# A language-model tower: eight gathers moved from the setup into the first attention, GpSimd's roots set between gathers, the first turn given one pair, the last outputs transposed ahead of the seventh pair's second features

### What does this kernel compute?

```python
h = take(W.T, x) masked where x == 0                # L0_tok: [16, 512, 64]
n = layernorm(h)
Q, K, V = n @ Wq.T, n @ Wk.T, n @ Wv.T               # L0_attn
scores = Q @ K.T / sqrt(64)                          # per sequence, 512 x 512
h = h + softmax(scores, axis=1) @ V                  # softmax over the queries
h = h + L0_ffn(layernorm(h))                         # router, 8 experts, top 2
h = h + L1_attn(layernorm(h))                        # 8 heads, top-32 sparse softmax
h = h + L1_ffn(layernorm(h))                         # shared and routed layers
```

### Which lines change?

Setup gathers one pair (eight tiles) and not two. In the attention GpSimd issues two gathers of the next pair, then a root, then the remaining gathers, and masks the pair; from turn 1 on, roots stand after two and after six gathers of a pair. VectorE and ScalarE finish all four score blocks of pair 0 before pair 1 is normalised and copied; TensorE transposes pair 1 after the scores of pair 0. In the last turn `second_features` of the sixth pair comes before `apply`, and at the end `tokens_first` of the eighth pair comes before `second_features` of the seventh, with the waits and ScalarE's copies in that order too.

```diff
 setup, POOL
-            for tile in range(4 * T):
+            for tile in range(2 * T):
...
-            pool.wait_ge(gathered, 4 * T * 16)
+            pool.wait_ge(gathered, 2 * T * 16)
 attention0, POOL
             def gather(n, tiles):
-                if n >= 6:
+                if n >= 5:
                     pool.wait_ge(embedded, n - 3)
...
             def embed(n):
-                if n >= 2:
-                    pool.wait_ge(gathered[n % 4], (n + 2) // 4 * 16 * TILES)
+                if n:
+                    pool.wait_ge(gathered[n % 4], (n + 3) // 4 * 16 * TILES)
...
             embed(0)
-            embed(1)
-            reciprocal_root(0, var1, rstd1, 0)
-            reciprocal_root(0, var1, rstd1, 1)
-            gather(2, range(TILES))
-            embed(2)
-            gather(3, range(TILES))
-            for n in range(PAIRS):
+            for n in range(3):
+                gather(n + 1, range(2))
+                reciprocal_root(0, var1, rstd1, n)
+                gather(n + 1, range(2, TILES))
+                embed(n + 1)
+            gather(4, range(2))
+            for n in range(1, PAIRS):
+                if n + 2 < PAIRS:
+                    reciprocal_root(0, var1, rstd1, n + 2)
+                if n + 3 < PAIRS:
+                    gather(n + 3, range(2, 6))
+                reciprocal_root(1, var2, rstd2, n - 1)
+                if n + 3 < PAIRS:
+                    gather(n + 3, range(6, TILES))
+                    embed(n + 3)
                 if n >= 2:
                     save_normed(n - 2)
-                if n + 3 < PAIRS:
-                    embed(n + 3)
                 if n + 4 < PAIRS:
-                    gather(n + 4, range(T))
-                if n + 2 < PAIRS:
-                    reciprocal_root(0, var1, rstd1, n + 2)
-                if n + 4 < PAIRS:
-                    gather(n + 4, range(T, TILES))
-                if n:
-                    reciprocal_root(1, var2, rstd2, n - 1)
+                    gather(n + 4, range(2))
 attention0, DVE
             stats1(0)
             norm1(0)
+            for k in range(T):
+                maxima(0, k)
             stats1(1)
-            maxima(0, 0)
-            maxima(0, 1)
-            for n in range(PAIRS):
+            norm1(1)
+            scale_values(0)
+            maxima(1, 0)
+            maxima(1, 1)
+            stats1(2)
+            for n in range(1, PAIRS):
 attention0, PE
             def tokens_first(n):
                 pe.wait_ge(oT_sb, n + 1)
-                if n == PAIRS - 1:
-                    pe.wait_ge(x2T_sb, 2 * n)
-                elif n >= 2:
+                if n >= 2:
                     pe.wait_ge(x2T_sb, 2 * n - 2)
...
             def second_features(n):
                 pe.wait_ge(x2_ready, n + 1)
-                if n == PAIRS - 2:
+                if n == PAIRS - 1:
                     pe.wait_ge(x2T_sb, 2 * n)
                 else:
-                    pe.wait_ge(h_added, min(n + 2, PAIRS))
+                    pe.wait_ge(h_added, n + 2)
...
             for n in range(PAIRS):
-                if n + 1 < PAIRS:
+                if n and n + 1 < PAIRS:
                     tokens(n + 1)
                 score(n, 2)
                 score(n, 3)
                 if n:
                     tokens_first(n - 1)
+                else:
+                    tokens(1)
+                if n == PAIRS - 1:
+                    second_features(n - 2)
...
                 apply(n)
-                if n >= 2:
+                if 2 <= n < PAIRS - 1:
                     second_features(n - 2)
...
+            tokens_first(PAIRS - 1)
             second_features(PAIRS - 2)
-            tokens_first(PAIRS - 1)
             second_features(PAIRS - 1)
 attention0, ACT
             copy_xT(0)
             copy_mixT(0)
-            for n in range(PAIRS):
+            for k in range(T):
+                weigh(0, k)
+            copy_xT(1)
+            copy_mixT(1)
+            for n in range(1, PAIRS):
...
             copy_x2T(PAIRS - 3)
+            copy_oT(PAIRS - 1)
             copy_x2T(PAIRS - 2)
-            copy_oT(PAIRS - 1)
             copy_x2T(PAIRS - 1)
```

More of the change, by code:

```diff
@@ L410, in _ @@
                     stats1(n + 2)
-                if n:
-                    add_outputs(n - 1)
-                    stats2(n - 1)
+                add_outputs(n - 1)
+                stats2(n - 1)
                 if n + 1 < PAIRS:
@@ L550, in _ @@
                 weigh(n, 1)
-                if n:
-                    copy_oT(n - 1)
+                copy_oT(n - 1)
                 if n + 1 < PAIRS:
```

### What did one profiled run look like?

The page is one execution under the profiler, slowest core; times in us unless marked ns, Lnnn a source line. Parts: engine busy times, 40 slices in busy tenths (PEclk is TensorE's granted clock), DMA queues, the critical chain, the costliest instruction groups (busy, mean ns, idle before and its releaser), DMA issues.

```text
span 2617.6 us, 48377 instructions
## 1 busy us (share of the span) xinstructions
PE 2123.3 (81%) x11818; PEld 1309.1 (50%) x11818; DVE 2320.6 (89%) x8836; ACT 1733.3 (66%) x3285; POOL 1937.9 (74%) x3034
## 2 busy tenths in 40 slices
PE   3673748888888888888888889888888888888886
PEld 1221315555555555555555555555555555555554
DVE  3662969999999999999999999999999999999993
ACT  2342427777777777677777777676777776777773
POOL 6721437887787878787888787878878787878883
PEclk9886869999999999899999999999999999999997
DMA  1000100000000000000000000000000000000000
GB/s 36 16 1 12 21 8 11 11 17 11 20 10 20 8 20 10 20 8 20 10 20 10 13 15 10 20 10 19 8 20 10 20 9 19 10 20 10 20 8 13
DMA packets 58269, 37.54 MB, mean 14 GB/s; under 512 B 37804, under 2 KB 48560, under 8 KB 58129
## 3 DMA queue, kind: packets, MB, share of 16 engines
q1 hardware_dynamic: 55285, 33.53, 5.6%
q0 software_dynamic: 2048, 2.10, 0.4%
q10 hardware_dynamic: 796, 0.58, 0.1%
HBM read 13.91 MB, written 2.10 MB: 6 GB/s over the span
## 4 chain that ended last, share of the span: by engine, by line
DVE 42%; PE 26%; issue 8%; ACT 4%; POOL 3%; SPq 2%; DMA 1%; DVEq 1%; POOLq 0%; ACTq 0%
DVE c_largest L1512 11%; DVE c_left L1510 10%; PE c_ps_o L1063 8%; PE c_ps_s L1044 6%; DVE c_left_lesser L1502 4%; DVE c_greater L1473 4%; DVE c_greater L1504 4%; DVE c_largest L1514 4%; DVE c_greater L1500 4%; PE c_ps_t L1051 3%; ACT c_scores L1230 2%; PE c_ps_f L1088 2%; ACT c_expT L1245 2%; PE c_ps_s L1031 1%; PE c_ps_f L1095 1%
## 5 line engine op out<-in xcount | busy, mean ns | idle before, releaser
L1063 PE MATMUL c_ps_o<-c_expT,c_vals 128*33 128x128 f32 x5120 | 671.3, 279 | 267.7 <-ACT c_expT L1245 263.7
L1063 PEld LDWEIGHTS c_ps_o<-c_expT,c_vals 128*33 128x33 f32 x5120 | 529.2, 112 | 549.5 <-ACT c_expT L1245 509.2
L1434 POOL TENSOR_TENSOR c_masked<-c_scores,c_masked 128x516 f32<-128x516 f32 x512 | 655.4, 1280 | 39.5 <-ACT c_masked L1235 30.5
L1235 ACT ACTIVATE c_masked<-c_scores,c_shift 128x516 f32<-128x516 f32 x512 | 370.8, 724 | 370.4 <-POOL c_shift L1427 366.9
L1044 PE MATMUL c_ps_s<-c_kT,c_qT 128*128 128x512 f32 x1024 | 553.8, 624 | 11.7 <-ACT c_kT L1207 9.2
L1510 DVE MATCH_REPLACE8 c_left<-c_largest,c_left 128x274 f32<-128x274 f32 x1024 | 434.2, 424 | 0.0
L1512 DVE MAX8 c_largest<-c_left 128x8 f32<-128x274 f32 x1024 | 432.2, 422 | 0.0
L1353 POOL TENSOR_TENSOR c_lesser<-c_both,c_greater 128x258 int32<-128x258 int32 x512 | 375.0, 732 | 55.8 <-DVE c_greater L1473 2.4
L1240 ACT ACTIVATE c_masked<-c_masked,c_shift 128x516 f32<-128x516 f32 x512 | 370.7, 724 | 43.9 <-POOL c_masked L1434 43.7
L1230 ACT ACTIVATE c_scores<-c_ps_s 128x512 f32<-128x512 f32 x512 | 300.2, 586 | 137.0 <-PE c_ps_s L1044 137.0
L1245 ACT ACTIVATE c_expT<-c_ps_t 128x640 f32<-128x640 f32 x512 | 357.6, 698 | 19.3 <-PE c_ps_t L1053 19.2
(11 more groups left out here) (181 smaller groups left out, 2816.9 us busy)
## 6 DMA issues: line engine op xcount, KB each, us to landing
c_x_in<-normedT SPq DMA_DIRECT2D x128, 128.0 KB
c_w_routed<-in_w_routed SPq DMA_DIRECT2D x64, 129.0 KB, 2.0
c_w_qk<-w_qk SPq DMA_DIRECT2D x128, 16.2 KB
c_vals<-mem_v SPq DMA_DIRECT2D x128, 0.5 KB
out<-c_result SPq DMA_DIRECT2D x16, 128.0 KB, 2.0
c_w_vm<-w_vm SPq DMA_DIRECT2D x64, 18.3 KB
e_w<-in_w_b SPq DMA_DIRECT2D x32, 32.5 KB, 1.8
hidden<-in_table,token_ids POOLq DMA_INDIRECT x64
```

The costliest lines, as they stand in the source:

```text
L1063: last = nc.tensor.matmul(ps_o[0:HV, j * P:(j + 1) * P], vals[u][:, c, :], expT[j % 2][:, c, :], start=(c == 0), stop=(c == T))
L1235: nc.scalar.activation(masked[j % 2][:, :], scores[u][:, j, :], ACT.Relu, scale=-STEEP, bias=shift[:, j, 1:2]).then_inc(dropped, 1)
L1434: nc.gpsimd.tensor_tensor(masked[j % 2][:, :], scores[u][:, j, :], masked[j % 2][:, :], ALU.subtract) \
```

### How fast was the old version?

| | before |
|---|---|
| time, median of 3 runs | 2624.8 us (2624.76 to 2625.4) |
| profiled execution: time / span | 2619.36 us / 2617.6 us |
| granted TensorE clock, mean | 0.952 |
| busy over the whole span: DVE / PE / POOL / ACT | 89% / 81% / 74% / 66% |
| busy in the first 66 us: DVE / PE / POOL / ACT | 25.61 / 21.68 / 41.58 / 13.37 us |
| first instruction of the first attention | 27.14 us |
| last activation of the first attention | 214.08 us |
| gathers in setup / in the first attention | 16 / 48 |

### What did the forecast say?

GpSimd was taken to pace the first attention's start, VectorE to bound the unchanged second attention; 10.8 us kept after turn 1 plus 4.2 us at the end gave 15 us, hence 2610 us, range 2604 to 2617 us.

### Did it help?

The kernel now needs 0.58% less time.

| | before | after |
|---|---|---|
| time, median, first comparison (4 runs each) | 2625.1 us | 2608.68 us (2607.27 to 2615.81) |
| ratio after / before, 95% interval | | 0.9942 (0.9924 to 0.9961) |
| profiled execution: time / span | 2619.36 / 2617.6 us | 2615.81 / 2614.0 us |
| granted TensorE clock, mean of that execution | 0.952 | 0.945 |
| first attention's first instruction | 27.14 us | 16.74 us |

The median fell by 16.4 us, 0.6%. The two traces do not show that much: the program after is 11.5 us ahead at the router, 9.9 us at the second attention and 3.6 us at the end of the span. The last step happens in the second attention, whose code did not change, and the traced execution after is the longest of its four; the experiments come back to it.

What follows compares the result with a forecast made beforehand.

Steps and rivals of the forecast that it cites:

- The setup ends 10 us earlier.: Setup: with eight gathers, not sixteen, the last issue is at 12.47 us and the stage ends near 17.2 us, 10 us earlier.
- The third pair is normalised near 57 us in place of 70.1, because its root no longer waits for sixteen gathers.: First attention: with roots between gathers and turn 0 needing one pair, third pair normalised near 57 us, not 70.1 us.
- Turn 1 waits for the fourth pair's masking near 67 us, takes about 18 us, and 10.8 us remain.: First attention, turn 1: waiting for masking near 67 us makes it about 18 us, not 15.3; some 10.8 us remain.
- From there GpSimd's work fits into a turn.: First attention, later turns: a turn takes 18 to 20 us, and GpSimd's 17.5 us of work a turn fits.
- The new end saves 4.2 us.: End of the first attention: last output copy no longer stands behind the seventh pair's features, saving about 4.2 us.
- The sum of 15 us: Setup and first attention together: some 10.8 us remaining plus about 4.2 us at the end, giving 2609.8 us.
- The strongest way to the other side: First attention: GpSimd's eight extra gathers make turns 1 to 4 each lose 4.5 us; about 2628 us; slower, chance 0.04.

### Why was the prediction right, and what it missed?

The forecast was 2610 us, 15 us under the time before; measured were 2608.68 us, and 2610.64 us on a second measurement in which the kernel before took 2621.57 us. Direction and range held. The main cause is shown: GpSimd issues gathers one after the other, some 1.25 us each, and what starts the pairs stood behind them in its list, so eight gathers fewer in setup help only together with the new orders. With the setup cut to eight gathers alone, the third pair was still normalised at 70.46 us (70.13 before) and the kernel took what it took before (ratio 0.9999, interval 0.9989 to 1.0009); with the new orders and sixteen gathers in setup the gain was not clear of nothing (ratio 0.9991, interval 0.9981 to 1.0001); with both it was 0.4 to 0.6%. With both, but the roots of the first three pairs behind all eight gathers of the next pair, the router started at 209.48 us, 3.0 to 4.5 us later than with the change and 8.5 us earlier than before. So the roots between gathers are a part, and in that kernel only the first of the three roots was held up by gathers; the rest is the setup together with a first turn that needs one pair, and the new end. How the rest divides was not tried with one edit at a time.

- "The setup ends 10 us earlier." The attention's first instruction moved from 27.14 to 16.74 us, 10.4 us. Right, and right too that nothing is left of it if the orders stay.
- "The third pair is normalised near 57 us in place of 70.1, because its root no longer waits for sixteen gathers." Measured 56.33 us. The wait of 14.28 us became 2.13 us. In the old list it was twenty gathers, sixteen of the third and fourth pairs and four of the fifth (38.26 to 68.04 us before), and twelve of them came between the third pair's own masking and its root; the time came out right all the same. Walking one engine's list item by item with the durations of the old trace was enough for this.
- "Turn 1 waits for the fourth pair's masking near 67 us, takes about 18 us, and 10.8 us remain." The wait ended at 66.49 us, the turn took 17.5 us, and 11.6 us remained. Right, though by the forecast's own figures 13.1 us at the third pair less 2.7 us in the turn leave 10.4 us.
- "From there GpSimd's work fits into a turn." This step failed, by 3.4 us: it left the later turns as long as before. From the fourth to the eighth pair the changed kernel took 79.35 us (73.79 to 153.14), the kernel before 75.98 us (85.42 to 161.40). GpSimd's work did fit, but its order made a new wait: the save of the second normalised rows now stands behind the masking, which stands behind the landing of the gathers, and VectorE waited 1.07, 0.71 and 0.43 us for it in three turns, 2.2 us together. Another 0.9 us is in the output matmuls of four of these turns, 23.55 us together in place of 22.68; this part is spread, since the traces have 22.7 to 24.3 us for it, whatever the list. Without these matmuls the stretch took 53.3 us in both traces with the old list (before, and with the setup alone) and 55.6 to 56.2 us in the six with the new one. So the new list cost 2.2 to 2.9 us here. A kernel with only the save moved back was not tried, so that the wait for the save is the cause is read from the traces alone.
- "The new end saves 4.2 us." With the old end put back the router started at 211.00 us, 4.5 and 6.0 us later than in two traces of the change. Up to there the size was right, if anything small. That it reaches the end of the program is not shown: with the old end the kernel took 2610.82 us, and the change measured again 2610.64 us, each 0.9958 of the kernel before beside it. In the traces some 1.2 us went again in router and experts, which the prediction had left alone: from the router's first work to the second attention's first load it was 146.2 to 146.6 us in the three traces with the old end and 147.4 to 147.9 us in the five with the new one. The first eight expert matmuls took 5.1 to 5.4 us with the old end and 6.2 to 6.7 us with the new, in a stretch with a granted clock of 0.58 to 0.59 and 0.52 where it was read. Why the clock rose later there is open. The second attention took 2250.0 to 2250.2 us in those three traces and 2253.0 to 2256.6 us in the five; each trace is one execution, and the traced one of the change was its longest run, so whether the end has a part in that is open too.
- The sum of 15 us was therefore too large as a statement of what the change does: the traces of the change show 11.5 and 13.0 us at the router and 9.9 and 11.5 us at the second attention, and the second measurement 10.9 us. That the first measurement came within 1.4 us of the forecast is luck: its 16.4 us came near 15 because its four runs of the kernel before all lay high. The second attention, with the same code, took from 2250.0 to 2256.6 us in eight traces, and that spread is larger than the term that was missed.
- The strongest way to the other side, GpSimd delaying each masked pair by 4.5 us in four turns, did not happen: of turns 1 to 4 only turn 1 waited for a masked pair, for 2.62 us.

That a gain ahead of the router is carried to the end was tried by itself: with the changed kernel's setup lengthened to the old length, the lead over the kernel before was 2.2 us at the router and 2.2 us in time, the latter with an interval of 0.5 to 5.5 us. So most of the gain went with the setup's 10 us, and how much of it reaches the end is known to some 2.5 us either way.

### What carries over to other kernels?

When an engine issues transfers and also does small work that others wait for, lay its list out item by item with the durations of the trace, and place each small item so that it is reached when its input is there: with eight in place of two gathers ahead of the first root, the first pair was normalised 7.1 us later (29.64 in place of 22.57 us). An item that waits for its input anyway, as the second and third root did, loses nothing behind gathers. Here moving work between phases paid only with the order that hides it; measure the parts alone and together. And follow each item that was pushed back to whoever frees a buffer by it: here VectorE waited 2.2 us for a copy of 0.61 us that had been put behind a masking.

### What did the runs show of the hardware?

A gather of 128 rows by indirect DMA occupied GpSimd for 0.94 or 0.95 us in most rows, with 0.30 us to the next, in setup and in the attention alike (0.98 to 1.23 us for the first one behind another instruction, and up to 1.47 us for the last one of the setup in some traces), and its data could be used 1.4 to 1.7 us after the row's end. The timeline of the changed kernel, last gather of the second pair and the masking of that pair:

```profile
29.17 0.94 POOL L283 DMA_INDIRECT hidden<-in_table,token_ids  x1 [0.30 <-issue]
...
31.79 1.04 POOL L291 TENSOR_TENSOR hidden<-hidden,a_not_pad 128x512 f32<-128x512 f32 x1 [1.67 <-DMA hidden<-in_table,token_ids]
```

The Trainium skill, in "Perfetto Trace Analysis", section "DMA Instruction — SWDGE (GPSIMD)", says that the profiled end of such an instruction is the end of making descriptors, not of moving the data; this trace agrees, with the 1.67 us between the row's end and the masking. The Trainium skill's page "DMA: Bandwidth & Descriptors", section "Anatomy of one DMA — SWDGE (gpsimd) path", calls the cost of making descriptors small and variable; for these gathers the trace shows 0.94 us of GpSimd's time each. It is this cost, more than the landing, that paced the start: before the change twenty gathers, 1.25 us apart, filled some 25 of the 29.8 us from 38.26 us to the third pair's root at 68.08 us, and the two waits for landing there were 1.61 and 1.49 us.

VectorE's eight normalisings of a pair mostly took 1.87 us. In the kernel with the first roots behind the gathers they took 2.60 us for each of the first three pairs, and each time GpSimd began to mask a pair just then:

```profile
29.59 1.03 POOL L291 TENSOR_TENSOR hidden<-hidden,a_not_pad 128x512 f32<-128x512 f32 x1
29.64 2.60 DVE L349 TENSOR_SCALAR a_xn<-hidden,a_mean_var,a_rstd 128x64 f32<-128x64 f32 x8 [10.18 <-POOL a_rstd L298]
```

That the masking is the cause was not tried by itself.

The same code's time moved by up to 10.2 us over the three comparisons (the kernel before: 2615.88 to 2626.12 us). In the first comparison the changed kernel's longest run had the lowest mean granted clock and its shortest the highest: 2615.81 us at 0.945, 2608.42 and 2608.94 at 0.949, 2607.27 at 0.952. In the second measurement the order was looser: 2613.56 us at 0.945, 2613.27 at 0.947, but 2608.89 at 0.948 and 2610.64 at 0.951. A change worth 0.4% needs more than three runs of each side.
